# Moving the first and last work of a 16-batch attention pipeline between its turns (graph attention, cosine attention and FFN, one core)

**Trace summary.** One profiled execution on the slowest core, in us unless ns is written; L12 is line 12 of the kernel. 1 busy time (PEld: TensorE's weight loads), 2 busy tenths in 40 slices (PEclk: granted clock), 3 DMA queues, 4 the chain that ended last, 5 costly groups with the idle time before them and its releaser, 6 DMA issues.

```text
span 788.5 us, 15010 instructions
## 1 busy us (share of the span) xinstructions
PE 730.5 (93%) x4708; PEld 520.3 (66%) x4708; DVE 498.6 (63%) x1047; ACT 443.6 (56%) x733; POOL 322.8 (41%) x550
## 2 busy tenths in 40 slices
PE   4798999999996689999999999998889999999997
PEld 2587788888874345555555555555557888888885
DVE  2158999989988657767676767666515544434432
ACT  0325555555553367767676767666656555556553
POOL 1024655656554245555555555554542212222200
PEclk9989999999999799999999999999989999999999
DMA  8831334423311766667666776666500000000001
GB/s 240 294 88 43 116 84 125 117 80 115 116 32 32 126 160 136 146 149 147 147 148 146 142 150 148 146 147 154 132 14 1 28 13 14 27 29 27 14 27 40
DMA packets 83096, 79.65 MB, mean 101 GB/s; under 512 B 22942, under 2 KB 71710, under 8 KB 83054
## 3 DMA queue, kind: packets, MB, share of 16 engines
q1 hardware_dynamic: 81726, 78.95, 40.9%
q10 hardware_dynamic: 1328, 0.16, 0.1%
HBM read 57.13 MB, written 21.66 MB: 100 GB/s over the span
## 4 chain that ended last, share of the span: by engine, by line
PE 57%; ACT 6%; DVE 2%; issue 2%; POOL 1%; ACTq 0%; DVEq 0%; POOLq 0%
PE ps L1677 11%; PE ps L1691 11%; PE ps L1498 7%; PE ps L1570 6%; PE ps L1556 6%; PE ps L1608 4%; ACT probsT L912 4%; PE ps L1508 3%; PE ps L1589 2%; PE ps L1524 1%; PE ps L1601 1%; ACT part_pairs L935 1%; PE ps L1706 1%; PE ps L1662 1%; PE ps L1490 1%
## 5 line engine op out<-in xcount | busy, mean ns | idle before, releaser
L912 ACT ACTIVATE probsT<-ps 128x1024 f32<-128x1024 f32 x128 | 130.5, 1020 | 24.7 <-PE ps L1556 24.6
L1313 DVE TENSOR_TENSOR hidden_low<-hidden,hidden_high 128x512 fp32r<-128x512 f32 x64 | 46.1, 721 | 114.7 <-ACT hidden_high L1006 66.9
L1003 ACT ACTIVATE hidden<-ps,b_fc 128x512 f32<-128x512 f32 x64 | 44.1, 689 | 73.5 <-PE ps L1677 72.5
L1556 PEld LDWEIGHTS ps<-q_stack,k_stack 49*128 49x128 f32 x512 | 38.3, 185 | 60.3 <-ACT probsT L912 36.0
L1570 PE MATMUL ps<-probsT,v_ones 128*32 128x256 f32 x1024 | 70.2, 394 | 4.7 <-ACT probsT L912 4.5
L699 POOL TENSOR_TENSOR scores<-scores,row_max 128x640 f32<-128x640 f32 x32 | 42.2, 1318 | 76.7 <-DVE row_max L1042 76.7
L1556 PE MATMUL ps<-q_stack,k_stack 49*128 49x256 f32 x512 | 64.8, 331 | 7.9 <-ACT probsT L912 6.8
L1205 DVE TENSOR_REDUCE neg_max<-ps 128x4 bf16<-128x344 f32 x128 | 59.4, 506 | 15.2 <-PE ps L1524 15.2
L1498 PE MATMUL ps<-w_qkv,x1T 128*128 128x512 f32 x128 | 64.7, 628 | 3.2 <-DVE part_pairs L1212 3.2
L1416 PE MATMUL ps<-x_res,w_q 128*128 (+1 forms) x256 | 65.2, 400 | 0.0
L1416 PEld LDWEIGHTS ps<-x_res,w_q 128*128 128x128 f32 x256 | 48.5, 199 | 11.5 <-issue 5.5
(11 more groups left out here) (181 smaller groups left out, 1707.6 us busy)
## 6 DMA issues: line engine op xcount, KB each, us to landing
parts_dram<-part_pairs SPq DMA_DIRECT2D x64, 256.0 KB
q_stack<-parts_dram SPq DMA_DIRECT2D x96, 128.0 KB, 5.1
k_stack<-parts_dram SPq DMA_DIRECT2D x96, 128.0 KB, 5.6
adj<-in_adj SPq DMA_DIRECT2D x16, 440.0 KB, 3.4
xT<-in_xT SPq DMA_DIRECT2D x16, 256.0 KB, 2.7
x_res<-in_x SPq DMA_DIRECT2D x16, 256.0 KB, 3.4
x_in<-in_x SPq DMA_DIRECT2D x16, 256.0 KB, 2.7
gate_rows<-rows_dram SPq DMA_DIRECT2D x16, 256.0 KB, 7.0
```

What stands on the lines that cost most here:

```text
L912: nc.scalar.activation(probsT[:, s % 4, :], ps[:, COLS:COLS + 2, :].rearrange("p a n -> p (a n)"), ACT.Exp).then_inc(exp_made, 1)
L1003: nc.scalar.activation(hidden[:, s % RAW, :], ps[:, FC1[s % FC1_BANKS], :], ACT.Gelu, bias=b_fc1[:, m:m + 1]).then_inc(gelu_made, 1)
L1313: nc.vector.tensor_tensor(hidden_parts[1][:, s % H_SLOTS, :], hidden[:, s % RAW, :], hidden_parts[0][:, s % H_SLOTS, :], ALU.subtract).the ...
L1556: mm = nc.tensor.matmul(ps[:, COLS + j, kt * N:(kt + 1) * N], k_stack[at, par, s, kt * P:(kt + 1) * P], q_stack[at, par, s, :], start=True ...
```

**Old kernel.**

| what | value |
|---|---|
| median of 3 runs | 794.09 us |
| the profiled execution: its own time, its span | 790.3 us, 788.5 us |
| TensorE (PE) busy | 730.5 us, 93% of the span |
| VectorE (DVE) busy | 498.6 us, 63% |
| ScalarE (ACT) busy | 443.6 us, 56% |
| GpSimd (POOL) busy | 322.8 us, 41% |
| matmuls of queries and keys, L1498 | x128, 64.7 us |
| exponentials of the scores, L912 | x128, 130.5 us, 1020 ns each |
| fetches of q_stack and k_stack | x96 each, 5.1 and 5.6 us to landing |

**Computes.**

```python
ada = (silu(cond) @ ada_w.T + ada_b).reshape(B, 1, 6, C)         # B = 16, L = 256, C = 256
gamma1, gamma2, scale1, scale2, shift1, shift2 = [ada[:, :, i] for i in range(6)]
x1 = _ln(x) * (scale1 + 1.0) + shift1                            # x: result of the graph layer
qkv = (x1 @ mat_qkv_w.T + qkv_bias).reshape(B, L, 3, H, hd)      # H = 16, hd = 16
q, k, v = [transpose(qkv[:, :, i], (0, 2, 1, 3)) for i in range(3)]
q = _l2norm(q) * exp(minimum(scale_mul, MAX_SCALE_MUL))
k = _l2norm(k)
probs = softmax(einsum('bhqd,bhkd->bhqk', q, k))
o = einsum('bhqk,bhkd->bhqd', probs, v)
x = x + (o @ proj_w.T + proj_b) * gamma1
x2 = _ln(x) * (scale2 + 1.0) + shift2
x = x + (gelu(x2 @ fc1_w.T + fc1_b) @ fc2_w.T + fc2_b) * gamma2
```

**Change tried.**

- Turn 0 (the drain) makes batch 1's queries and keys too, in banks 4 and 5 (`FRONT_BANKS`), with their squares and sums of squares; batch 0's values follow behind the last graph transposes. Turn 1 leaves both out, by `in_turn(f)` and the test on `b`.
- The inverse roots of batch 1 go from VectorE to GpSimd (`ROOTS_ON_VECTOR` 1 instead of 2). On VectorE the first maxima of batch 0 stand ahead of batch 1's first guess.
- The two stores of ones into `k_stack` are issued by ScalarE's queue.
- In the turn with `c` = 14, batch 15's values are made in slot 0, not 2; the FFN's first pair has its statistics in slot 0, its normalisation in slot 4, its transposes in slot 7 and its scaling in slots 8 and 9, no more in the turn behind. GpSimd runs the pair's root ahead of the split of `w_fc1`.
- In the turn with `c` = 15 the projection goes to slot 6, the FFN's first two products to slots 2 and 5.

```diff
--- before.py
+++ after.py
@@ -484,7 +484,7 @@
 
     FC1, FC2_BANK, XT_BANK, OUT_BANK = (1, 4, 0), 2, 6, 5
     CHUNKS = 4
-    FIRST_AT = (4, 6)
+    FIRST_AT = (2, 5)
     OUT_AT = (2, 4)
 
     def norm_at(n):
@@ -548,7 +548,7 @@
 
     ROOT = 13
 
-    ROOTS_ON_VECTOR = 2
+    ROOTS_ON_VECTOR = 1
 
 
 
@@ -561,11 +561,28 @@
     QK_BANK, PV_BANK, SIDE, COLS = 2, 0, 5, 6
     ROW_BANKS = (4, 1)
     MAX_BANK = ROW_BANKS[1]
+
+    FRONT = 2
+    FRONT_BANKS = (4, 5)
+
+    def in_turn(f):
+        return f is not None and not (isinstance(f, int) and f < FRONT)
+
+    def qk_bank(f, tt):
+        return FRONT_BANKS[tt] if isinstance(f, int) and f == 1 else QK_BANK + tt
+
     MAX_AT = 5
 
     def back_at(c):
 
         return 1 if isinstance(c, int) and c == B - 1 else 3
+
+    def project_at(c):
+        return 6 if isinstance(c, int) and c == B - 1 else 5
+
+    def values_made_at(b):
+
+        return 0 if isinstance(b, int) and b == B - 1 else 2
 
     def groups(b, s):
         return () if b is None else GROUPS_AT[s]
@@ -676,10 +693,6 @@
         put_high(0, 0)
         put_low(0, 0)
         sp.wait_ge(x_made, B)
-        for c in range(C2):
-            at = HALF * c + KROWS
-            sp.dma_start(k_stack[at:at + 1].bitcast(F32).rearrange("o a h n -> o (a h n)").rearrange("o (p e) -> o p e", p=P),
-                         ones_r[:]).then_inc(key_ones_in, 16)
         turns(turn, sp, 4, first=1, last=B + 2)
 
 
@@ -770,6 +783,7 @@
         def turn(f, b, c, d, par):
             ahead = following(f)
             if isinstance(c, int) and c == B - 2:
+                ffn_root(0)
                 pool.wait_ge(g["late_weights"], g["LATE"])
                 split(w_fc1, w1_high, w1_low, w1_split)
             if ahead is not None:
@@ -781,8 +795,6 @@
                 bias(d)
             if f is not None:
                 blocks_of_pairs(f, par)
-            if isinstance(c, int) and c == B - 2:
-                ffn_root(0)
             if isinstance(c, int) and c == B - 1:
                 pool.wait_ge(parts_out, 2 * 16 * B)
                 pool.wait_ge(low_out, 2 * 16 * B)
@@ -809,8 +821,10 @@
         shift(B - 1, 1, 1)
         normalise(B - 1, 1, 0)
         normalise(B - 1, 1, 1)
+
+        pool.wait_ge(q_mm, 2 * B)
+        blocks_of_pairs(0, 0)
         pool.wait_ge(x_made, B)
-        blocks_of_pairs(0, 0)
         nc.gpsimd.memset(v_ones[:, :, :, :, HD:2 * HD], 1.0).then_inc(ones_set, 1)
         turns(turn, pool, 4, first=1, last=B + 2)
 
@@ -936,18 +950,17 @@
 
         def turn(f, b, c, d, par):
             for s in range(SLOTS):
-                if f is not None and s in (1, 2):
+                if in_turn(f) and s in (1, 2):
                     square(f, s - 1)
-                if b is not None and s == 3:
+                if b is not None and s == values_made_at(b) + 1:
                     take_v(b, 1 - par)
                 if following(f) is not None and s == 4:
                     shift_scale(following(f), 1 - par)
-                if isinstance(c, int) and c == B - 1 and s == 0:
-                    act.wait_ge(s_mm, GROUPS * B)
                 if c is not None and s < 8:
                     probabilities(c, s)
-                if isinstance(c, int) and c == B - 1 and s < C2:
-                    ffn_scale(0, (s,))
+                if isinstance(c, int) and c == B - 2 and s >= SLOTS - C2:
+                    act.wait_ge(s_mm, GROUPS * B)
+                    ffn_scale(0, (s - (SLOTS - C2),))
                 if d is not None and s == back_at(c) + 1:
                     add_bias_v(d)
                 if c is not None and s == 5:
@@ -984,15 +997,22 @@
         act.wait_ge(ada_out, 6 * C2)
         shift_scale(0, 0, QK_BANK + 1)
         take_weights(B - 2, 0)
+        square(0, 0)
         exponentials(B - 1, 1, 0)
         take_weights(B - 2, 1)
-        square(0, 0)
         exponentials(B - 1, 1, 1)
         square(0, 1)
+        shift_scale(1, 1)
         take_weights(B - 1, 0)
-        shift_scale(1, 1)
         take_weights(B - 1, 1)
         high(0, 0)
+        square(1, 0)
+        square(1, 1)
+        act.wait_ge(x_made, B)
+        for c in range(C2):
+            at = HALF * c + KROWS
+            act.dma_start(k_stack[at:at + 1].bitcast(F32).rearrange("o a h n -> o (a h n)").rearrange("o (p e) -> o p e", p=P),
+                          ones_r[:]).then_inc(key_ones_in, 16)
         turns(turn, act, 4, first=1, last=B + 2)
 
 
@@ -1149,7 +1169,9 @@
         def take_qk(f, tt):
             dve.wait_ge(qk_mm, T * f + tt + 1)
             ge(dve, sq_made, T * f)
-            nc.vector.tensor_tensor(qk[:, tt, :], ps[:, QK_BANK + tt, :], bias_qk[:], ALU.add).then_inc(qk_out, 1)
+            if isinstance(f, int):
+                ge(dve, qkn_made, f)
+            nc.vector.tensor_tensor(qk[:, tt, :], ps[:, qk_bank(f, tt), :], bias_qk[:], ALU.add).then_inc(qk_out, 1)
 
 
 
@@ -1244,35 +1266,37 @@
                     unit_qk(f)
                 for n in groups(b, s):
                     maxima(b, n)
+                if isinstance(f, int) and f == 1 and s == 1:
+                    first_guess(f)
+                    for k in range(C2):
+                        nc.vector.tensor_scalar(b_gated[:, k, :], ada[:, k, :], b_proj[:, k:k + 1], None, ALU.mult).then_inc(gated_bias, 1)
                 if ahead is not None and s == 0:
                     norm_stats(nc, x_res, ahead, stats, stats_made)
                     dve.wait_ge(stats_made, T * (f + 2))
-                if f is not None and s == 1:
+                if in_turn(f) and s == 1:
                     sum_squares(f, 0)
-                if f is not None and s < 2:
+                if in_turn(f) and s < 2:
                     take_qk(f, s)
                 if ahead is not None and s == 0:
                     norm_moments(nc, stats, mean_var, mv_made)
                 if ahead is not None and s == 2:
                     normalise(ahead)
-                if f is not None and s == 2:
+                if in_turn(f) and s == 2:
                     sum_squares(f, 1)
                     first_guess(f)
-                if isinstance(f, int) and f < ROOTS_ON_VECTOR and s == 2:
-                    roots(f)
                 if d is not None and s == back_at(c):
                     divide(d)
-                if d is not None and s == back_at(c) + 3:
+                if d is not None and s == project_at(c) + 1:
                     gate(d)
                 if f is not None and s == 6:
                     rests(f, par)
                 if d is not None and s == 8:
                     residual(d)
                 if isinstance(c, int) and c == B - 2:
-                    if s == 4:
+                    if s == 0:
                         statistics(0)
                         ffn_moments(0)
-                    if s == 8:
+                    if s == 4:
                         dve.wait_ge(v_mm, B)
                         ffn_normalise(0)
                         nc.vector.tensor_scalar(b2_gated[:], ada[:, C2 + 1, :], b_fc2[:, 1:2], None, ALU.mult).then_inc(b2_made, 1)
@@ -1329,26 +1353,28 @@
 
 
         graph_scores(B - 1, 1, 0)
+        take_qk(0, 0)
         graph_scores(B - 1, 1, 1)
         normalise(1)
-        take_qk(0, 0)
         sums(B - 1, 1, 0)
+        dve.wait_ge(g["late_weights"], g["LATE"])
         take_qk(0, 1)
         sum_squares(0, 0)
-        sums(B - 1, 1, 1)
         sum_squares(0, 1)
         first_guess(0)
+        sums(B - 1, 1, 1)
         take_output(B - 2)
         roots(0)
+        unit_qk(0)
+        take_qk(1, 0)
         graph_residual(B - 2, 0)
-        dve.wait_ge(g["late_weights"], g["LATE"])
-        unit_qk(0)
         take_output(B - 1)
+        take_qk(1, 1)
+        rests(0, 0)
         graph_residual(B - 1, 1)
+        sum_squares(1, 0)
+        sum_squares(1, 1)
         dve.wait_ge(x_made, B)
-        for k in range(C2):
-            nc.vector.tensor_scalar(b_gated[:, k, :], ada[:, k, :], b_proj[:, k:k + 1], None, ALU.mult).then_inc(gated_bias, 1)
-        rests(0, 0)
         turns(turn, dve, 4, first=1, last=B + 2)
 
 
@@ -1492,10 +1518,10 @@
 
         def make_qk(f, par, tt):
             pe.wait_ge(x1_out, C2 * (f + 1))
-            if tt == 0:
+            if tt == 0 and in_turn(f):
                 ge(pe, rest_made, 2 * f)
             for k in range(C2):
-                mm = nc.tensor.matmul(ps[:, QK_BANK + tt, :], x1T[:, par, k, tt * P:(tt + 1) * P], w_qkv[:, k, 0:2 * F],
+                mm = nc.tensor.matmul(ps[:, qk_bank(f, tt), :], x1T[:, par, k, tt * P:(tt + 1) * P], w_qkv[:, k, 0:2 * F],
                                       start=(k == 0), stop=(k == C2 - 1))
             mm.then_inc(qk_mm, 1)
 
@@ -1516,6 +1542,7 @@
                 ge(pe, m_out, b)
                 if isinstance(b, int) and b == 0:
                     pe.wait_ge(mixT_made, C2 * B)
+                    pe.wait_ge(qk_out, FRONT * T)
             if tt == 0:
```

(25 more changed lines are left out.)

**Outcome.** About level: a run takes 0.47% less time than it did.

| | before | changed |
|---|---|---|
| median | 793.78 us | 790.67 us |
| ratio to before | 1 | 0.9953, 95% interval 0.9934 to 0.9973 |
| the profiled execution: its time, its span | 790.3, 788.5 us | 791.3, 789.4 us |

The kernel became 3.1 us faster, within 2%, where 10 us had been forecast; 790.67 us lies above the range of 778 to 790.

What follows compares the result with a forecast made beforehand. TensorE was taken to bound the steady attention turns, which the change leaves alone; gains were its idle time at head and tail: 794.1 - 5 - 5 = 784 us, range 778 to 790.

Steps and rivals of the forecast that it cites:

- the head: Drain of the graph stage, turns 1 and 2: closing TensorE's idle time gives about 5 us, not the whole idle time.
- its tail: Turns 14 and 15: filling TensorE's waits between ScalarE's exponentials and moving work there gives an estimated 5 us.
- The drain takes more work and still ends at about the same place: End of the graph stage: drain still ends near 254 us, the four maxima near 263 instead of 268.
- Turn 2 then starts near 267 us: Maxima's DMA releases turn 2 near 267 instead of 272.34; last fetch, issued at 262.17, lands near 266 to 267.
- The fetches start sooner: SyncE's queue before turn 2: without the two stores of ones, the stacks' last fetch lands near 266 to 267 us.
- The clock: Front of turn 2: TensorE is emptier there, so the lower clock may stay; no size given.
- 1.2, 1.09 and 1.8 us: Tail: values fill 1.2 of turn 14's idle time, transposes (1.09) leave turn 15, projection regains 1.8 if the clock holds.
- GpSimd's chain for batch 1 ends late: Strongest slow side: 13 small steps end late, the stack misses turn 3, two 5 us stalls give 796 us.

Runs made afterwards that it cites:

- another variant of the whole change: The whole change, with batch 0's row of maxima sent on ScalarE's queue right behind its making, not SyncE's behind the fetches; 791.31 us, ratio 0.9976.
- the kernel with the filled head: The whole change plus 76 unread transposes of the identity in the waits of turn 1, to keep TensorE at work; 790.72 us, ratio 0.9963.

**Why the prediction was wrong.**

The prediction said that the head of the attention (the drain of the graph stage, turns 1 and 2) and its tail (turns 14 and 15) would each give 5 us, from 794 to 784 us. The kernel took 790.67 us, 3.1 us less than before.

**The main cause: the head gave nothing that can be measured.** Turn 2 cannot begin before the stacks of batch 0 are full, the two tiles into which twelve DMAs of 128 KB fetch its queries and keys, and the change leaves these bytes as they are; and what the start did gain, TensorE lost again in turn 2 at the lower of its two clocks. With the head's part of the change alone the kernel took 792.04 us against 792.7 (ratio 1.0008, interval 0.999 to 1.0025). With the whole change, but 0.47 of the 1.5 MB of batch 0's fetches left out, the first scores of turn 2 began 2.5 us sooner and the kernel took 787.59 us, where another variant of the whole change, which fetches all of them, took 791.31 us on the same chip. The part of the clock is read from rows and was not taken away in a run.

Point by point:

- *The drain takes more work and still ends at about the same place, and the maxima come about 5 us sooner.* Right. TensorE was busy 22.2 of 24.4 us in the drain (16.9 of 24.8 before), and the maxima were transposed 32.4 us behind the drain's first raw scores instead of 39.3, 7.0 us sooner.
- *Turn 2 then starts near 267 us, 5 us sooner, as the last fetch is issued at 262.2 and lands 5 us later.* This step failed. It added a median landing time to an issue time, as if fetches that are queued together landed side by side. They don't: in the changed kernel the DMA engines were busy without a gap from 262 to 271 us (144 GB/s), and the landings grew from 3.5 us for the quickest fetch to 8.3 us for the last one. The trace before the change showed it too: its last fetch took 7.1 us and landed at 269.7 us, 2.6 us ahead of turn 2. So the row of maxima was the last thing to arrive there, but without it turn 2 could have begun 2.6 us sooner at most, not 5. With the maxima ahead, the stacks became the limit, and they filled at 273.4 us, 41.8 us behind the drain's first raw scores instead of 40.5. The first scores began 0.8 us sooner in the profile of the change, 1.8 us in that of the head alone; over the five profiles of kernels with the changed head and all of the bytes they lie from 1.8 us sooner to 0.4 us later.
- *The fetches start sooner since the stores of ones leave SyncE's queue.* This failed too. The first fetch waits for the stores of the high parts to land: it was issued 6.15 us behind their issue after the change, 6.37 us before. That is 0.2 us, and as the stores themselves came 0.5 us later, the first fetch was issued 28.3 us behind the drain's first raw scores instead of 28.0. Moving the row of maxima to ScalarE's queue as well left the first scores where they were, 0.3 us later by one profile each. The Trainium skill says, in "DMA: Bandwidth & Descriptors", section "Issuing engines are not separate DMA queues", that transfers started by different engines run on the same 16 DMA engines and interleave, so that only issue time is saved. The runs agree: the row that ScalarE's queue issued at 264.9 and 266.2 us landed at 274.1, 0.4 us behind the last fetch of SyncE's queue.
- *The clock: "TensorE is then emptier in front of turn 2, and the lower clock may stay".* It was named, but no price was put into the sum. In turn 1 TensorE was busy 6.0 of 17.9 us, and went into turn 2 at the lower clock: the first query and key matmuls took 3.29 us (3.73 with the head alone) instead of 1.95. Turn 2 grew from 20.2 to 21.3 (21.8) us, and to 21.3 to 21.8 in all six profiles with the changed head. That took back what the start had gained; turn 3 began 0.35 us later in the profile of the change, 0.15 us sooner in that of the head alone. An attempt to hold the clock up with idle transposes did not do so: they ended 2.9 us before turn 2 could begin, and the lower clock was back by then. So this price is read from the rows and not taken away in a run.
- *The tail gives 5 us.* The mechanism was right, the size was not; nor was the 5 a sum, as its terms that had a figure (1.2, 1.09 and 1.8 us) give 4.1. The tail's part alone took 789.86 us against 792.7, 2.8 us less (ratio 0.9966, interval 0.9949 to 0.9982). In the profiles of before and after turn 14 gave 0.5 us (the estimate had been 1.2) and turn 15 gave 1.6. The term that was mis-sized is the clock, 1.8 us that were to come back: the projection did come down from 3.78 to 2.00 us, but the lower clock didn't go, it met the work that now stands where the projection stood:

```profile
574.72 1.11 PE L1630 MATMUL ps<-ident,o_tok 128*128 128x128 f32 x4 [0.64 <-DVE o_tok L1245]
575.82 0.77 PE L1705 MATMUL ps<-x_high_even,w_high 128*128 128x512 f32 x1
...
578.65 0.80 PE L1585 MATMUL ps<-q_stack,k_stack 49*128 49x256 f32 x4
579.38 1.92 PE L1599 MATMUL ps<-probsT,v_ones 128*32 128x256 f32 x16
...
583.28 0.51 PE L1705 MATMUL ps<-x_high_even,w_high 128*128 128x512 f32 x1
...
584.90 0.50 PE L1585 MATMUL ps<-q_stack,k_stack 49*128 49x256 f32 x4
585.33 2.00 PE L1637 MATMUL ps<-w_proj,oT 128*128 128x256 f32 x8
```

The six matmuls of the FFN's first product took 2.8 us from 575.82 to 578.65 instead of the 1.6 of the second product's six from 583.28 to 584.90, four transposes 1.11 instead of 0.66, four score matmuls 0.80 instead of 0.50, and sixteen matmuls with the values 1.92 instead of 1.07: 2.8 us together. In the kernel before, the same count over the projection, the transposes, the scores and the values is also 2.8 us. So nothing of the 1.8 us came back. With waits filled so that this product ran at the full clock, turn 15 was 1.0 us shorter, but it had a wait of 2.0 us for batch 15's stack ahead of it and the lower clock behind that wait; the whole kernel took 788.88 us (ratio 0.9955, against 0.9953 of the change), which doesn't decide what the clock is worth here.
- *GpSimd's chain for batch 1 ends late, and the kernel ends at 796 us.* This way to the slow side did not come: the 13 steps took from 259.81 to 264.73 us, nine us before turn 2 began.

What stays open: the distances in the profiles explain 1.5 us (0.35 us lost up to turn 3, 1.85 us won from there) of the measured 3.1, whose ratio's interval is 2.1 to 5.2 us in time. The profile of the kernel before may be part of the reason: it is of an execution of 790.3 us with a mean granted clock of 0.980, while the median is 793.78. Of 30 further executions of that kernel on one chip the 9 with a mean clock of 0.980 or more took 790.3 to 791.4 us, and the 21 with 0.971 to 0.978 took 792.0 to 797.0; in 23 more on another chip the tendency was the same, with exceptions. No trace was kept of one of the longer ones, so where they lose is not shown. Beside that, the drain alone begins between 229.3 and 231.7 us in the profiles of kernels with the same graph stage.

**What to carry to other kernels.**

When a start waits for several things, take each of them away on paper and ask what comes last then; a transfer that shows no wait in the trace may have landed shortly before the one that does, here 2.6 us. Fetches that are issued together are priced by the landing of the last one, or by their bytes at the rate that the trace shows with the DMA engines full, not by issue plus a median landing: 1.5 MB at 144 GB/s are about 11 us, and from the first issue to the last landing it took 12.5 us before and 13.5 us after. And where a stretch runs at the lower clock, moving its most costly instruction elsewhere doesn't bring the difference back: the next one in its place pays it.

**What the runs showed of the hardware.**

- Twelve fetches of 128 KB with rows of 1 KB fill the 16 DMA engines at about 145 GB/s; with a third fewer bytes the share fell from 1.10 to 0.75 over the same ten us.
- A row of 8 KB in each of two DMAs landed 2.7 us behind its first issue with the DMA engines idle (kernel before). Beside the fetches it landed 0.4 us behind the last of them, both from the same queue and from another one, where that was 9.2 us behind its first issue.
- The last of the same twelve fetches landed 40.8 to 42.9 us behind the mark in five kernels that all issued the first at 28.3.
- The granted clock fell in turn 15 of the changed kernel although no wait of TensorE in turns 14 and 15 ahead of it was longer than 1.2 us: it was 1.00 from 573 to 574 us and 0.50 from 575 us on. In turn 1 of the kernel with the filled head it was at full through 4.97 us of transposes and fell at 274.0 us, 2.1 us into the wait behind them.
